# A two-layer graph kernel: the opening of the first layer, with smaller first loads and a new order of queues

**Profile.** One profiled execution on the slowest core, in us unless ns is written; L12 is line 12 of the kernel. 1 busy time (PEld: TensorE's weight loads), 2 busy tenths in 40 slices (PEclk: granted clock), 3 DMA queues, 4 the chain that ended last, 5 costly groups with the idle time before them and its releaser, 6 DMA issues.

```text
span 355.5 us, 6514 instructions
## 1 busy us (share of the span) xinstructions
PE 341.5 (96%) x2472; PEld 324.3 (91%) x2472; DVE 274.0 (77%) x476; ACT 263.8 (74%) x362; POOL 59.8 (17%) x115
## 2 busy tenths in 40 slices
PE   8986999999999999999899999999999999999993
PEld 8976999999999999988798999999999999898892
DVE  4564887888888888786888758988669986688775
ACT  4445777778888875678999868988769988497730
POOL 1424223222222223230000000300003000021002
PEclk9989899999999999999999999999999999999999
DMA  7985243316337400713453310442201713111001
GB/s 246 288 279 205 70 192 130 122 31 236 121 118 110 159 0 3 236 37 112 87 181 120 118 61 13 165 139 100 89 31 61 235 62 118 62 59 61 0 18 44
DMA packets 13375, 40.16 MB, mean 113 GB/s; under 512 B 3360, under 2 KB 5536, under 8 KB 11680
## 3 DMA queue, kind: packets, MB, share of 16 engines
q1 hardware_dynamic: 13344, 39.74, 34.6%
HBM read 37.63 MB, written 2.11 MB: 112 GB/s over the span
## 4 chain that ended last, share of the span: by engine, by line
PE 81%; DVE 8%; DMA 5%; ACT 3%; issue 1%; POOL 0%; SPq 0%; POOLq 0%; ACTq 0%
PE e_acc L905 15%; PE e_acc L903 15%; PE e_acc L904 15%; PE agg L903 7%; PE agg L904 7%; PE agg L905 7%; PE agg L899 3%; PE e_acc L899 3%; DMA rows<-adj_t 3%; PE g_out L903 2%; PE g_out L905 2%; PE g_out L904 2%; DVE e_lo L747 2%; DMA x<-x 1%; DVE e L742 1%
## 5 line engine op out<-in xcount | busy, mean ns | idle before, releaser
L905 PE MATMUL e_acc<-h_hi,e_lo 128*128 128x258 f32 x256 | 72.3, 282 | 0.0
L904 PE MATMUL e_acc<-h_lo,e_hi 128*128 128x258 f32 x256 | 72.3, 282 | 0.0
L903 PE MATMUL e_acc<-h_hi,e_hi 128*128 128x258 f32 x256 | 72.2, 282 | 0.0
L903 PE MATMUL e_acc<-x_hi,blk_hi 128*128 128x256 f32 x224 | 64.9, 290 | 0.0
L905 PE MATMUL e_acc<-x_hi,blk_lo 128*128 128x256 f32 x224 | 63.8, 285 | 0.0
L904 PE MATMUL e_acc<-x_lo,blk_hi 128*128 128x256 f32 x224 | 63.5, 283 | 0.0
L747 DVE TENSOR_TENSOR e_lo<-e,e_hi 128x1024 fp32r<-128x1024 f32 x32 | 39.1, 1223 | 20.6 <-ACT e_hi L500 20.4
L903 PE MATMUL agg<-ct_hi,x_hi 128*128 128x512 f32 x128 | 50.3, 393 | 1.0 <-DVE ct_lo L737 1.0
L905 PE MATMUL agg<-ct_hi,x_lo 128*128 128x512 f32 x128 | 50.1, 392 | 0.0
L904 PE MATMUL agg<-ct_lo,x_hi 128*128 128x512 f32 x128 | 50.1, 391 | 0.0
L904 PEld LDWEIGHTS e_acc<-h_lo,e_hi 128*128 128x128 f32 x256 | 48.4, 189 | 1.1
(11 more groups left out here) (123 smaller groups left out, 660.0 us busy)
## 6 DMA issues: line engine op xcount, KB each, us to landing
c<-adj_t SPq DMA_DIRECT2D x32, 512.0 KB, 3.3
rows<-adj SPq DMA_DIRECT2D x13, 1024.0 KB, 4.8
rows<-adj_t SPq DMA_DIRECT2D x4, 512.0 KB, 5.2
x<-x SPq DMA_DIRECT2D x4, 512.0 KB, 5.1
out<-z SPq DMA_DIRECT2D x3, 512.0 KB, 3.3
rows<-adj SPq DMA_DIRECT2D x2, 512.0 KB, 5.8
sl_rows<-sl_scratch SPq DMA_DIRECT2D x4, 256.0 KB, 4.8
w_f<-w_cat SPq DMA_DIRECT2D x1, 520.0 KB, 4.5
```

What stands on the lines that cost most here:

```text
L903: nc.tensor.matmul(dst, hi, mv_hi, start=start, stop=False)
L904: nc.tensor.matmul(dst, hi, mv_lo, start=False, stop=False)
L905: return nc.tensor.matmul(dst, lo, mv_hi, start=False, stop=stop)
```

**Old kernel.**

| what | before |
|---|---|
| median of 3 runs | 357.69 us (356.97 to 359.14) |
| the profiled execution: time, span | 357.24 us, 355.5 us |
| PE busy | 341.5 us (96%) |
| DVE, ACT, POOL busy | 274.0 us (77%), 263.8 us (74%), 59.8 us (17%) |
| chain that ended last | PE 81%, DVE 8%, DMA 5%, ACT 3%, issue 1% |
| read from memory | 37.63 MB |

**Computes.**

```python
inc = adj + (adj > 0) / max(sqrt(count of positives in the row), 1e-12)
x = layernorm(x + (inc @ x) / sum(inc, axis=-1))          # first layer
h = x @ W_sa
s_left, s_right = h @ a_left, h @ a_right
e = where(adj != 0, exp(-leaky_relu(s_left[:, None] + s_right[None, :], 0.01)), 0)
x_a = (e / (sum(e, axis=1) + 1e-5)) @ h
x_b = adj @ (x @ W_gcnb) + b_gcnb
x = layernorm(x + sigmoid(gate_a * x_a + gate_b * x_b))   # second layer; gates are sigmoids of x and adj @ x
```

**Patch.** The first half of block 0 and the first quarter of `x` are each loaded as two pieces with a semaphore of their own, and split in two pieces on ScalarE (both) and VectorE (block 0). The waits of TensorE on blocks 0 and 1 count quarters where they counted halves. `wt` and `a_col`, which `score_weights` needs, are issued after the third load of `x`; `x` quarter 3 and the second half of block 1 come behind block 2. `keep_busy` goes from 32 to 20. On TensorE, block 2 is turned ahead of both late quarters of block 1, and `turn_x1(0)` comes behind the first half of block 2's product. On VectorE the last quarter of `x` is split whole (GpSimd had two of its four tiles), the second split of block 2 and the sum of block 1 come earlier, and on ScalarE the second split of block 2 and the signs of block 4 do.

```diff
@@ -149,6 +149,8 @@
         w_in, wt_in, a_in, b_in = sem("w_in"), sem("wt_in"), sem("a_in"), sem("b_in")
         hi0_done, lo0_done, pos0_done = [[sem(f"{name}_done{b}") for b in range(2)] for name in ("hi0", "lo0", "pos0")]
         x_pad = sem("x_pad")
+
+        direct_in, x0_in, xhi0_first = [sem(f"direct_in{i}") for i in range(2)], sem("x0_in"), sem("xhi0_first")
         posacc_done, cnt0_done, cntg0_done = sem("posacc_done"), sem("cnt0_done"), sem("cntg0_done")
         scale0_done, deg0_done, rdeg0_done, sum0_done = sem("scale0_done"), sem("deg0_done"), sem("rdeg0_done"), sem("sum0_done")
         id0, id1, h_pad, half_set = sem("id0"), sem("id1"), sem("h_pad"), sem("half_set")
@@ -198,8 +200,11 @@
         def blk_part(t, i):
             return t[:, tiles_of(i), :].rearrange("p t c -> p (t c)")
 
-        def as_tiles(b, i):
-            return direct[b][:, cols_of(i)].rearrange("p (t c) -> p t c", c=P)
+        def as_tiles(b, t):
+            return direct[b][:, t.start * P:t.stop * P].rearrange("p (t c) -> p t c", c=P)
+
+        def quarters(q, n):
+            return slice(q * QT, (q + n) * QT)
 
         def flat(t):
             return t[:, :, :].rearrange("p j n -> p (j n)")
@@ -232,34 +237,38 @@
                              sl_dram[0:1, g * GN:(g + 1) * GN].partition_broadcast(P)).then_inc(slrow_in, 16)
 
 
-            load_part(0, 0)
-            load_x(0)
+            def load_piece(i):
+                cs = slice(i * QT * P, (i + 1) * QT * P)
+                sp.dma_start(rows[:, 0, cs], adj_t01[0][:, cs]).then_inc(direct_in[i], 16)
+
+            load_piece(0)
+            sp.dma_start(x1[:, 0:QT // 2, :], x[:, 0:QT // 2, :]).then_inc(x0_in, 16)
+            sp.dma_start(x1[:, QT // 2:QT, :], x[:, QT // 2:QT, :]).then_inc(x_in[0], 16)
+            load_piece(1)
             load_x(1)
-            sp.wait_ge(part_in[0][0], 16)
+            sp.wait_ge(direct_in[0], 16)
             load_part(1, 0)
             sp.wait_ge(x_in[0], 16)
             load_part(0, 1)
+            load_x(2)
             sp.wait_ge(x_in[1], 16)
-            load_x(2)
-            sp.wait_ge(part_in[1][0], 16)
-            load_x(3)
-            sp.wait_ge(part_in[0][1], 16)
-            load_part(1, 1)
-            sp.wait_ge(x_in[2], 16)
-            load_part(2, 0)
-            sp.wait_ge(x_in[3], 16)
-            load_part(2, 1)
-            sp.wait_ge(part_in[1][1], 16)
             sp.dma_start(wt[:, :, :], wt_sa).then_inc(wt_in, 16)
             sp.dma_start(a_col[:, :, :], a_cols).then_inc(a_in, 16)
+            load_part(2, 0)
+            sp.wait_ge(part_in[1][0], 16)
+            load_part(2, 1)
+            sp.wait_ge(part_in[0][1], 16)
+            load_x(3)
+            sp.wait_ge(x_in[2], 16)
+            load_part(1, 1)
             sp.wait_ge(part_in[2][0], 16)
             sp.dma_start(w_f[:, :, :], w_cat).then_inc(w_in, 16)
             sp.wait_ge(part_in[2][1], 16)
             for b in range(3, NB):
                 once(sp, rows_in, 16 * (b - 3))
                 if b < 5:
-                    sp.wait_ge(lo0_done[b - 3], 2)
-                    sp.wait_ge(pos0_done[b - 3], 2)
+                    sp.wait_ge(lo0_done[b - 3], NQ)
+                    sp.wait_ge(pos0_done[b - 3], NQ)
                 else:
                     sp.wait_ge(inc_done, through(b - 3, 1))
                 sp.dma_start(rows[:, b % 3, :], adj_b[b]).then_inc(rows_in, 16)
@@ -352,15 +361,15 @@
                 pool.wait_ge(whi_done, 1)
                 pool.tensor_tensor(w_lo[:, k, :], w_f[:, k, :], w_hi[:, k, :].bitcast(F32), ALU.subtract).then_inc(wlo_done, 1)
 
-            for t in range(2 * QT, NB - 2):
+            for t in range(2 * QT, 3 * QT):
                 x_to_lo(t)
             scale_of(2)
             scale_of_direct(0)
             w_to_lo(0)
             w_to_lo(1)
             rsqrt_of_var(0)
+            scale_of(3)
             scale_of_direct(1)
-            scale_of(3)
             for b in range(2, L + 1):
                 x1_to_lo(b - 2)
                 rsqrt_of_var(b - 1)
@@ -430,28 +439,44 @@
                 act.wait_ge(vcol_done, 2)
                 nc.scalar.copy(w_hi[:, :, :], w_f[:, :, :]).then_inc(whi_done, 1)
 
-            def direct_hi(b, i):
-                act.wait_ge(part_in[b][i], 16)
-                nc.scalar.copy(hi_0[b][:, tiles_of(i), :], as_tiles(b, i)).then_inc(hi0_done[b], 1)
-
-            direct_hi(0, 0)
-            x_to_hi(0)
+            def direct_ready(b, q):
+                if b == 0 and q < 2:
+                    act.wait_ge(direct_in[q], 16)
+                else:
+                    act.wait_ge(part_in[b][q // 2], 16)
+
+            def direct_hi(b, q, n):
+                direct_ready(b, q)
+                nc.scalar.copy(hi_0[b][:, quarters(q, n), :], as_tiles(b, quarters(q, n))).then_inc(hi0_done[b], n)
+
+            def first_x_to_hi():
+                act.wait_ge(x0_in, 16)
+                nc.scalar.copy(x_hi[:, 0:QT // 2, 0:D], x1[:, 0:QT // 2, :]).then_inc(xhi0_first, 1)
+                act.wait_ge(x_in[0], 16)
+                nc.scalar.copy(x_hi[:, QT // 2:QT, 0:D], x1[:, QT // 2:QT, :]).then_inc(xhi_done, 1)
+
+            direct_hi(0, 0, 1)
+            first_x_to_hi()
+            direct_hi(0, 1, 1)
             x_to_hi(1)
-            direct_hi(1, 0)
-            direct_hi(0, 1)
+            direct_hi(1, 0, 2)
+            direct_hi(0, 2, 2)
             x_to_hi(2)
+            half_count()
             x_to_hi(3)
-            half_count()
-            direct_hi(1, 1)
+            direct_hi(1, 2, 2)
             score_weights()
+            split_hi(2, 0)
+            split_hi(2, 1)
             signs(3)
-            split_hi(2, 0)
             positives(3)
+            signs(4)
             turned_x1_hi(0)
             for b in range(2, L):
-                split_hi(b, 1)
-                if b + 2 < NB:
-                    signs(b + 2)
+                if b > 2:
+                    split_hi(b, 1)
+                    if b + 2 < NB:
+                        signs(b + 2)
                 x1_to_hi(b - 2)
                 split_hi(b + 1, 0)
                 h_to_hi(b - 2)
@@ -617,6 +642,8 @@
 
             def x_to_lo(first, last):
                 q = first // QT
+                if q == 0:
+                    dve.wait_ge(xhi0_first, 1)
                 dve.wait_ge(xhi_done, q + 1)
                 t = slice(first, last)
                 nc.vector.tensor_tensor(x_lo[:, t, 0:D], x1[:, t, :], x_hi[:, t, 0:D].bitcast(F32),
@@ -656,18 +683,21 @@
                 dve.wait_ge(part_pos, 1)
                 nc.vector.tensor_tensor(cnt[:, :], cnt2[:, 0:1], cnt2[:, 1:2], ALU.add).then_inc(cnt_done, 1)
 
-            def direct_pos(b, i):
-                dve.wait_ge(part_in[b][i], 16)
-                t = NB // 2 + i * NB // 4
-                nc.vector.tensor_scalar(pos_0[b][:, t:t + NB // 4, 0:D],
-                                        direct[b][:, cols_of(i)].rearrange("p (t c) -> p t c", c=D),
-                                        0.0, None, ALU.is_gt).then_inc(pos0_done[b], 1)
-
-            def direct_lo(b, i):
-                dve.wait_ge(hi0_done[b], i + 1)
-                t = tiles_of(i)
-                nc.vector.tensor_tensor(lo_0[b][:, t, :], as_tiles(b, i), hi_0[b][:, t, :].bitcast(F32),
-                                        ALU.subtract).then_inc(lo0_done[b], 1)
+            def direct_pos(b, q, n):
+                if b == 0 and q < 2:
+                    dve.wait_ge(direct_in[q], 16)
+                else:
+                    dve.wait_ge(part_in[b][q // 2], 16)
+                t = NB // 2 + q * QT // 2
+                nc.vector.tensor_scalar(pos_0[b][:, t:t + n * QT // 2, 0:D],
+                                        direct[b][:, q * QT * P:(q + n) * QT * P].rearrange("p (t c) -> p t c", c=D),
+                                        0.0, None, ALU.is_gt).then_inc(pos0_done[b], n)
+
+            def direct_lo(b, q, n):
+                dve.wait_ge(hi0_done[b], q + n)
+                t = quarters(q, n)
+                nc.vector.tensor_tensor(lo_0[b][:, t, :], as_tiles(b, t), hi_0[b][:, t, :].bitcast(F32),
+                                        ALU.subtract).then_inc(lo0_done[b], n)
 
             def direct_count(b):
                 dve.wait_ge(posacc_done, b + 1)
@@ -691,35 +721,39 @@
                 nc.vector.scalar_tensor_tensor(out=y[:, :], in0=y[:, :], scalar=rdeg[:, c], in1=x1[:, b, :],
                                                op0=ALU.mult, op1=ALU.add).then_inc(y_done, 1)
 
-            direct_pos(0, 0)
-            direct_lo(0, 0)
+            direct_pos(0, 0, 1)
+            direct_lo(0, 0, 1)
             x_to_lo(0, QT)
+            direct_pos(0, 1, 1)
+            direct_lo(0, 1, 1)
             x_to_lo(QT, 2 * QT)
-            direct_pos(1, 0)
-            direct_lo(1, 0)
-            direct_pos(0, 1)
-            direct_lo(0, 1)
-            x_to_lo(NB - 2, NB)
+            direct_pos(1, 0, 2)
```

(44 more changed lines are left out.)

**Outcome.** Faster: a run takes 1.4% less time than it did.

The changed kernel took 353.28 us (median of 4 runs, 351.36 to 353.63) against 357.61 us for the kernel before beside it: a ratio of 0.9862, with a 95% interval of 0.9815 to 0.9909. It is faster by 4.3 us, 1.4%.

What follows compares the result with a forecast made beforehand. The prediction took TensorE, busy for 96% of the span, to bound the kernel. Gains of 9.1 us less 3.6 given back left 5.5 us, for a forecast of 352.2 us with a range of 349.8 to 356.0.

Steps and rivals of the forecast that it cites:

- 9.1 us gained: Sum of gains on TensorE: opening 1.3, small load's wait 1.7, block 0's norm wait 2.7, clock loss 3.4 us.
- 3.6 given back: Sum of losses: 1.2 us in block 0's last quarter, about 0.7 at `project_h(0)`, 1.7 for one lowered clock.
- Both waits and both clock losses, 4.4 and 3.4 us, go: TensorE's waits for the small load (1.7 us) and block 0's norm (2.7) go; their clock loss of 3.4 may go.
- The opening gains 1.3 us: At TensorE's start, fewer identity turns and smaller first pieces let products start near 5.9 instead of 7.20 us, gaining 1.3.
- Block 0's last quarter waits 1.2 us for x: Quarter 3 of x lands late, split by VectorE between block 2's `inc` halves; TensorE waits 1.2 us in block 0.
- `project_h(0)` waits 0.7 us: On TensorE, `project_h(0)` waits about 0.7 us because block 1's sum stands ahead of it on VectorE.
- One of the new waits lowers the clock, 1.7 us: One wait like those in block 0's last quarter or at `project_h(0)` may still lower TensorE's clock once, costing 1.7 us.
- The loop keeps the gain: The loop behind the change is full on TensorE and should keep the 5.5 us left after the losses.

**Why the forecast was near in its sum and wrong in five of its terms.**

The forecast was 352.2 us, from 9.1 us gained and 3.6 given back; measured were 353.28 us against 357.61.

**The main cause is that TensorE no longer runs dry around blocks 0 and 2, neither for the small load nor for block 0's norm, and so also keeps its clock.** In the kernel before it waited 1.7 us for `a_col` and 2.7 us for the norm, and the granted clock was 0.78 and 0.79 in the stretches of 7.7 and 8.0 us at these waits. In the changed kernel both waits are gone and the clock is 1.00. Both parts are needed for the full gain. With the small load early and the old order, the time was 356.73 us against 357.37: the wait for the norm grew to 4.5 us and the clock loss behind it from 1.5 to 2.1 us. With the new order behind block 0 as well (the sum of block 0 ahead of block 2's splits on VectorE, and half of block 2's product ahead of `turn_x1(0)` on TensorE), and nothing else of the change, it was 354.14 us against 357.63. With the whole change but the small load late, it was 355.23 us against 357.63, 3.3 us worse than the change by the ratios. What the rest of the change gives (the order of the other loads, the pieces, the 20 turns) is open: 0.8 to 1.2 us by the ratios and more by the traces.

**Both waits and both clock losses, 4.4 and 3.4 us, go: right.** The clock losses were a little smaller than the 3.4 us, which came from the granted clock over a stretch: by TensorE's pace (four kinds of products at 0.86 instead of 0.48 us, and 16 products of block 2 at 0.21 instead of 0.12) they were 1.5 us each. Between the score weights and block 2's first product the changed kernel gained 4.17 us (14.50 against 10.33 us), the 2.7 us of the norm and the first clock loss among them. Ahead of that the lead had gone from -0.34 us at the second quarter of products to 1.46 at the score weights, and the small load's 1.7 us are nearly all of it.

**The opening gains 1.3 us: wrong, it gained nothing.** The products did start earlier, at 5.75 instead of 7.20 us. But quarter 1 of x, issued behind four smaller transfers (at 2.57 instead of about 1.6 us), reached ScalarE at 8.85 instead of 7.31 us, and the second quarter of products began at 10.04 instead of 9.70 us. In the four traces with this opening it began at 9.63 to 10.34 us, in the three with the old one at 9.60 to 10.07. The forecast looked at the first product alone and not at the second, which waits for the last of the loads in flight. With the first loads whole again, and 20 turns of the identity, the kernel took 352.33 us, against 352.02 for the changed kernel beside it: quarter 1 came in time, but the first products began at 6.90 us and ran at 0.86 us for a kind, so nothing was gained that way either.

**Block 0's last quarter waits 1.2 us for x: too large.** It waited 0.33 us, for ScalarE's cast. VectorE's split of quarter 3 was done at 22.3 us, and TensorE needed it at 22.5.

**`project_h(0)` waits 0.7 us: too small.** It waited 1.5 us, as block 1's sum stood ahead of the turned x1 on VectorE and began only at 33.80 us, held up 0.7 us by GpSimd's scale.

**One of the new waits lowers the clock, 1.7 us: it didn't.** Waits of 1.1 and 1.5 us left the clock at 1.00. This missing loss paid for the opening, which is luck: the forecast had counted one such loss, and none came.

**The loop keeps the gain: right for the loop, wrong for the stage behind it.** The lead of 5.3 us held through the loop, and 1.6 us were lost near 188 us, where nothing was changed. A store of 512 scores of 4 bytes took 11.6 us to land, as against 10.4 in the kernel before, and held up two `adj_t` loads. With that store taken away the kernel took 351.50 us, every run within 0.4 us, and the lead of 5.7 us was whole at the end. A second set of runs of the changed kernel lost 0.7 us of the lead by its trace, with a store of 10.3 us, and took 352.02 us; in four other traces with the store it took 8.6 to 9.8 us and TensorE lost nothing to it. So this loss changes from run to run.

The change's own worth, read at 48 us in three traces against the one trace of the kernel before, is 5.3 to 5.7 us. That is close to the 5.5 forecast, but by luck, as errors cancelled: -1.6 at the opening, -0.4 for the clock losses, +0.9 and -0.8 for the two waits and +1.7 for the clock, in sum -0.2.

**What to carry to other kernels.**

A wait that is taken away is worth only what the next wait on the same engine doesn't take back: look, before you price it, at when the next thing the engine needs is ready, and fix both together. Put work that needs nothing new (here half a block's product) between the work that produces a result and the work that needs its norm, and let the producer's chain go ahead of bulk work on VectorE. Cutting first loads into pieces starts the first product earlier (5.75 instead of 7.20 us here), but pays only if the last load in flight isn't what the second quarter waits for. A loss that changes from run to run can hide a difference of its own size between two medians; the starts of the same instruction in two traces show at which stage it arose.

**What the runs showed of the hardware.**

A wait of nearly the same length cost the clock in one place and not in others, in one and the same execution. With the small load late, TensorE waited 1.4 us for quarter 1 of x at 9 us, 1.4 us for `a_col` at 20 us and 1.3 us for the turned x1 at 37 us. The products behind the second wait ran at the lower clock, 0.86 us for a kind instead of 0.48, and the granted clock was 0.52 from 22.4 to 25.9 us; behind the first and the third it was 1.00. So the price of a gap can't be told from its length in these runs, and what decides it stays open here. The Trainium skill, "TensorE: Matmul & The Clock Gate", section "Part 1: The HAM clock gate", says that the clock has only two levels, full and half. The trace of the kernel before agrees, with a granted clock of 0.50 from 36.8 to 40.1 us, while block 2's products ran at 0.21 instead of 0.12 us, and the 0.78 and 0.79 of longer stretches are means.

The granted clock can read 1.00 where the pace is the lower one. With the first loads whole, the first products ran at 0.86 us for a kind from 6.9 to 10.4 us, and the granted clock of that stretch reads 1.00; at the start of a kernel the pace tells more.

A transfer of 2 KB can hold up a queue of 512 KB loads: the store of 512 scores took 8.6 to 11.6 us to land in seven traces, and the three loads around the slowest landed in 6.7 us at the median, instead of 3.2 without it.
